# Constant matmuls in TensorE's idle stretches of a two-layer kernel on one core

## The chip, the cores and the metric

The kernel runs on one core of one Trainium2 chip. The metric is the device time of one execution in microseconds (us), as the median of several runs. Engines are named as the profile names them: PE is TensorE (PEld its weight loads), DVE is VectorE, ACT is ScalarE, POOL is GpSimd, SP issues transfers.

## The reference

Four sub-layers are applied to 2048 rows of 128 numbers, and each adds the layer norm of its result to its input:

```python
x = x + _layernorm(_L0_attn_ref(_layernorm(x), ...))   # a state-space mixer in chunks of 128 rows
x = x + _layernorm(_L0_ffn_ref(_layernorm(x), ...))    # ternary MLP: silu gate, two gelu layers, down
x = x + _layernorm(_L1_attn_ref(_layernorm(x), ...))   # causal softmax attention, one head
x = x + _layernorm(_L1_ffn_ref(_layernorm(x), ...))    # each row through the one of 8 experts that fits it best
```

The mixer multiplies, for each chunk, masked and decayed score matrices with scaled rows, carries a state from chunk to chunk, gates the result and multiplies it by an output matrix. Here the input is one sequence, so attention is over 2048 rows. The fourth sub-layer takes the argmax of eight affinities for each row, sends the row through that expert's two matrices and gates the result.

## The kernel before

The program is written by hand for the five engines: in each stage every engine has its own list of instructions, executed in order, and the lists are tied by semaphores (`wait_ge`, `then_inc`). A stage is a block, and all engines meet at its end. The stages are `project` (input projection), `decays`, `scan` (the chunks of the mixer), `mlp`, `attention` (three blocks: projections, row maxima, probabilities and sums) and `experts` (two blocks: routing, then the slots of the experts). The rows lie in 16 tiles of 128 (`NT`), in four groups of 512 for the MLP and attention (`G`).

The places that the change touches, all in TensorE's lists:

- `scan`, lines 826 to 842. `turn` transposes a chunk's B and C, `scores` multiplies them, `state_sum` sums the new state, `terms` multiplies 16 scaled blocks for each chunk. Two turns and `scores(0)` stand ahead of the loop; the loop's first `scores(1)` waits until VectorE has masked the scores of chunk 0 (`b_masked`). Behind the loop the last two chunks are turned and multiplied by the output matrix (`y_turn`, `y_multiply`), each when VectorE has gated it (`b_gated`).
- `mlp`, lines 1037 to 1106. `turn(0)` transposes the first group once VectorE has normalised it; `up(0, ...)` makes four column blocks of the gated layer in two PSUM buffers, so that the third block (`m == 2`) waits until VectorE is done with the first (`d_gated`). Matrices are split into a high and a low part, each product is three passes. GpSimd makes one of the low parts at line 1184, VectorE the other two at line 1232.
- `attention`, first block, lines 1347 to 1374: for each group, four transposes (`turn`), then queries, keys and values.
- `attention`, second block, lines 1456 to 1473: TensorE scores 40 chunks into eight banks, VectorE reads the maximum of each (`chunk_read`), joins them and cuts them into three parts (`max_cut`), TensorE transposes these, ScalarE copies them back (line 1495).
- `experts`, first block, lines 1646 to 1675: transposes and eight-column affinity products, then the one-hot sums, the counts, and sixteen products that number the slots (line 1673). VectorE works out the slots from the counts in many small steps (lines 1751 to 1792).
- `experts`, second block, lines 1832 to 1874: GpSimd gathers the rows of a slot (line 1961), TensorE turns them, `up` and `down` multiply them, GpSimd writes the results back (line 1971).

Of the kernel before, what the change touches and what calls it, by code (L numbers as in the profile page):

```python
# [28 lines left out]
P = 128  # L29
T = 2048  # L30
D = 128
NT = T // P
# [83 lines left out]
class Program:  # L116
# [110 lines left out]
    def tiles(self, n):  # L227
        return range(NT)[self.half(n)]

# [420 lines left out]
def scan(p):  # L650
# [3 lines left out]
    S = p.sem  # L654
    with ExitStack() as s:
# [11 lines left out]
        pt = p.ps(s, "bct_psum", [P, 512])  # L667
        bank = p.ps(s, "score_psum", [P, 512])
# [5 lines left out]
        p_y = p.ps(s, "y_psum", [P, 512])  # L674
# [93 lines left out]
        def _(t):  # L768
# [9 lines left out]
            def scores(c):  # L778
                p.after(t, "b_turned_out", c)

                p.after(t, "b_masked", c - 1)
                p.after(t, "b_state", c - 1)
                for r in range(R):
                    ins = nc.tensor.matmul(pg[:, r * P:(r + 1) * P], bct[:, c % 3, r, :], bct[:, c % 3, R, :], start=True, stop=True)
                ins.then_inc(S("b_scores"), 1)
# [42 lines left out]
            scores(0)  # L828
            t.wait_ge(S("w_out_in"), 16)
# [10 lines left out]
            for c in (NT - 2, NT - 1):  # L840
                y_turn(c, c % 2)
                y_multiply(c)
# [126 lines left out]
def mlp(p):  # L969
# [6 lines left out]
    with ExitStack() as s:  # L976
# [26 lines left out]
        def hidden(g, m):  # L1003

            return FB * g + m + 1 + LEAD
# [28 lines left out]
        def _(t):  # L1034
# [10 lines left out]
            def up(g, blocks):  # L1045
                t.wait_ge(S("d_xt_out"), g + 1 + LEAD)
                for m in blocks:

                    t.wait_ge(S("d_gated"), hidden(g, m - 2))
                    for bank, name in ((pa, "w1"), (pb, "w2")):  # L1050
                        lo = columns[name] + m * P
                        for n, (wp, xp) in enumerate(passes):
                            ins = nc.tensor.matmul(bank[:, m % 2, :], w_parts[wp][:, lo:lo + P], xt_parts[xp][:], start=(n == 0), stop=(n == 2))
                    ins.then_inc(S("d_up"), 1)
# [32 lines left out]

            turn(0)
            t.wait_ge(S("weights_low"), 1)
# [201 lines left out]
def attention(p):  # L1291
# [8 lines left out]
    with ExitStack() as s:  # L1300
# [16 lines left out]
        with ExitStack() as b:  # L1317
# [28 lines left out]
            def _(t):  # L1346
# [7 lines left out]

                turn(0)
                t.wait_ge(S("att_in"), 80)
                for g in range(G):
                    if g < G - 1:
                        turn(g + 1)
# [86 lines left out]
        with ExitStack() as b:  # L1446
# [8 lines left out]
            def _(t):  # L1455
# [12 lines left out]

                t.wait_ge(S("max_cut"), 1)
# [120 lines left out]
def experts(p, out):  # L1590
# [7 lines left out]
    with ExitStack() as s:  # L1598
# [27 lines left out]
        with ExitStack() as b:  # L1626
# [18 lines left out]
            def _(t):  # L1645
# [16 lines left out]

                t.wait_ge(S("one_hot"), 1)
# [4 lines left out]

                t.wait_ge(S("tile_hot"), 1)
# [131 lines left out]
        with ExitStack() as b:  # L1801
# [27 lines left out]
            def _(t):  # L1829
# [33 lines left out]
                t.wait_ge(S("owners_ready"), 1)  # L1863
                turn(0, 0)
# [169 lines left out]
```

## Time and profile before

| | |
|---|---|
| median of 3 runs | 646.41 us (643.94 to 646.47) |
| the profiled execution | 646.58 us |
| its span, first to last instruction | 644.7 us |
| TensorE busy | 516.4 us, 80% of the span |
| VectorE busy | 404.4 us, 63% |
| GpSimd busy | 270.1 us, 42% |
| ScalarE busy | 239.0 us, 37% |
| mean granted clock of TensorE | 0.892 |

### The profile page before, as it was taken

Reading aid. Unit: us, or ns where it says so; the run is one execution under the profiler, and the core shown is the slowest. Engines: PE = TensorE matmul, PEld = TensorE weight load, DVE = VectorE, ACT = ScalarE, POOL = GpSimd, SP = SyncE. Lnnn points to the kernel's source line nnn. Section 1 sums busy time; section 2 is a strip of 40 time slices with the busy share of each in tenths; the row PEclk is TensorE's granted clock in tenths of the full one; section 3 lists DMA queues with packets and bytes.
Section 4 is the critical chain, followed back from the end, with each engine's and each line's share of the span. In section 5 each row is a group of like instructions: output and inputs, shape, how many; then the busy total and the mean of one; then the engine's idle time right before and its main releaser. Section 6 shows DMA issues by size and latency. Waiting matters only on the chain. (4 is left out here: it accounts for less than half of the span.)

```text
span 644.7 us, 8312 instructions
## 1 busy us (share of the span) xinstructions
PE 516.4 (80%) x2607; PEld 416.9 (65%) x2607; DVE 404.4 (63%) x969; ACT 239.0 (37%) x564; POOL 270.1 (42%) x273
## 2 busy tenths in 40 slices
PE   4966716999999999667899999978789887389840
PEld 2633315888888787445688887856679876388740
DVE  4539986989888998575444526168922535545437
ACT  3772600131222323136422344442047647044433
POOL 0005741678787877446323252330002001267733
PEclk9988857999999999868999999978969895598985
DMA  7000010000000000050000000060000002111222
GB/s 251 3 0 0 0 41 1 2 0 1 1 1 2 0 1 1 1 163 2 0 2 0 0 0 0 0 266 4 0 1 2 0 8 73 37 43 50 54 79 81
DMA packets 17430, 18.84 MB, mean 29 GB/s; under 512 B 4240, under 2 KB 14608, under 8 KB 17008
## 3 DMA queue, kind: packets, MB, share of 16 engines
q1 hardware_dynamic: 15920, 15.36, 7.2%
q0 software_dynamic: 1472, 3.02, 1.8%
q8 instruction: 18, 0.29, 0.2%
q14 instruction: 20, 0.16, 0.1%
HBM read 14.77 MB, written 3.60 MB: 29 GB/s over the span
## 5 line engine op out<-in xcount | busy, mean ns | idle before, releaser
L819 PE MATMUL terms_psum<-x_scaled,scores 128*128 128x256 f32 x512 | 115.7, 380 | 1.2 <-DVE terms L913 1.2
L819 PEld LDWEIGHTS terms_psum<-x_scaled,scores 128*128 128x128 f32 x512 | 95.2, 191 | 13.1 <-issue 1.4
L691 POOL TENSOR_TENSOR x_scaled<-x_heads,source_scale 128x512 f32<-128x512 f32 x62 | 67.0, 1111 | 9.0 <-PEq L145 9.0
L272 POOL TENSOR_TENSOR x_res<-x_res,layer_out 128x128 f32<-128x128 f32 x48 | 22.9, 507 | 105.0 <-ACT layer_out L265 104.8
L1069 PE MATMUL hidden_psum<-hidden_high,mlp_weights_high 128*128 128x512 f32 x128 | 51.8, 405 | 7.7 <-ACT gelu_out L1140 3.6
L1069 PE MATMUL hidden_psum<-hidden_low,mlp_weights_high 128*128 128x512 f32 x128 | 50.4, 394 | 0.0
L1069 PE MATMUL hidden_psum<-hidden_high,mlp_weights_low 128*128 128x512 f32 x128 | 50.4, 394 | 0.0
L886 DVE TENSOR_TENSOR terms<-terms_psum,target_scale 128x768 f32<-128x768 f32 (+1 forms) x32 | 34.7, 1086 | 18.8 <-PE terms_psum L824 18.8
L682 POOL TENSOR_TENSOR terms<-terms 128x768 f32<-128x768 f32 x15 | 27.3, 1817 | 45.2 <-DVE terms L886 45.2
L691 DVE TENSOR_TENSOR x_scaled<-x_heads,scale_psum 128x512 f32<-128x512 f32 x75 | 46.0, 680 | 0.0
L1886 ACT ACTIVATE expert_hidden<-slot_up_psum,slot_vecs 128x128 f32<-128x128 f32 x92 | 26.3, 368 | 46.0 <-PE slot_up_psum L1845 46.0
L1530 PE MATMUL v_sum<-v_rows,probs 128*128 128x129 f32 x272 | 39.6, 289 | 2.2 <-ACT probs L1576 2.1
L1530 PEld LDWEIGHTS v_sum<-v_rows,probs 128*128 128x128 f32 x272 | 37.2, 201 | 5.2 <-ACT probs L1576 3.0
L857 DVE TENSOR_TENSOR scores<-score_psum,level_mask 128x2048 f32<-128x2048 f32 x16 | 36.4, 2277 | 3.5 <-issue 3.4
L1171 POOL TENSOR_TENSOR hidden_low<-silu_product,hidden_high 128x512 fp32r<-128x512 f32 x16 | 20.6, 1288 | 42.6 <-DVE hidden_high L1227 42.6
L1961 POOL DMA_INDIRECT slot_rows<-rows,slot_source x23 | 23.0, 1001 | 30.8 <-POOLq L1626 24.1
L1069 PEld LDWEIGHTS hidden_psum<-hidden_high,mlp_weights_high 128*128 128x128 f32 x128 | 24.4, 191 | 15.3 <-ACT gelu_out L1140 5.0
L1845 PE MATMUL slot_up_psum<-slot_turned,slot_weights 128*128 128x128 f32 x184 | 28.4, 303 | 6.9 <-DVE slot_turned L1906 6.6
L1177 POOL TENSOR_TENSOR hidden_low<-gelu_out,hidden_high 128x512 fp32r<-128x512 f32 x16 | 20.9, 1307 | 29.4 <-DVE hidden_high L1237 29.3
L1219 DVE SCALAR_TENSOR_TENSOR silu_part<-silu_part,w_psum 128x512 f32<-128x512 f32 x16 | 10.9, 684 | 33.5 <-ACT silu_part L1129 33.5
L1845 PEld LDWEIGHTS slot_up_psum<-slot_turned,slot_weights 128*128 128x128 f32 x184 | 24.6, 209 | 9.8 <-DVE slot_turned L1906 9.4
L736 ACT ACTIVATE layer_out<-y_psum 128x128 f32<-128x128 f32 x16 | 4.4, 278 | 68.8 <-PE y_psum L805 68.8
(297 smaller groups left out, 1205.7 us busy)
## 6 DMA issues: line engine op xcount, KB each, us to landing
expert_w<-in_ew1T SPq DMA_DIRECT2D x1, 2048.0 KB, 8.9
expert_w<-in_ew2T SPq DMA_DIRECT2D x1, 2048.0 KB, 13.3
x_res<-in_L_attn_x SPq DMA_DIRECT2D x4, 256.0 KB, 3.7
level_mask<-in_level_masks SPq DMA_DIRECT2D x1, 1024.0 KB, 9.8
mlp_late_weights<-in_h1T SPq DMA_DIRECT2D x1, 1024.0 KB, 5.2
mlp_late_weights<-in_h2T SPq DMA_DIRECT2D x1, 1024.0 KB, 8.9
rows<-payload SPq DMA_DIRECT2D x2, 512.0 KB, 3.2
layer_out<-routed SPq DMA_DIRECT2D x4, 256.0 KB, 3.9
```

Source lines behind the costliest of these rows:

```text
L272: self.nc.gpsimd.tensor_tensor(self.x[:, c, :], self.x[:, c, :], self.ao[:, c, :], ALU.add).then_inc(self.sem("x_added"), 1)
L682: engine.tensor_tensor(tm[:, k, 0:3, :], tm[:, k, 0:3, :], tm[:, k, 4:7, :], ALU.add).then_inc(S("b_half"), 1)
L691: return engine.tensor_tensor(heads(xs[:, k, level, :]), heads(p.xb[:, c, :]), e, ALU.mult)
L819: nc.tensor.matmul(p_terms[:, l, :], gm[:, k, j, r, :], xs[:, k, j, r * DI:(r + 1) * DI], start=(n == 0), stop=(n == len(parts) - 1))
L857: nc.vector.tensor_tensor(gm[:, k, :, :, :].rearrange("p l r m -> p l (r m)"), pg.unsqueeze(1).to_broadcast([P, LEV + 1, R * P]), p.gmask[ ...
L886: return nc.vector.tensor_tensor(tm[:, k, lo:hi, :].rearrange("p l (h q) -> p l h q", q=HD), p_terms[:, lo + 1:hi + 1, :].rearrange("p l ( ...
L1069: ins = nc.tensor.matmul(ph[:, m % 2, :], w_parts[wp][:, lo:lo + P], h[l][hp][:, kk, :], start=(kk == 0 and n == 0), stop=(kk == FB - 1 an ...
L1177: nc.gpsimd.tensor_tensor(h[1][1][:, m, :], gelu_out[:, m % 2, :], h[1][0][:, m, :], ALU.subtract).then_inc(S("d_gelu_low"), 1)
L1530: ins = nc.tensor.matmul(sums[j][:, 0:D + 1], probs[:, n % 4, j * P:(j + 1) * P], val[:, kb, :], start=(kb == 0), stop=(kb == TG * g + j))
L1845: ins = nc.tensor.matmul(ph[:, k, m * P:(m + 1) * P], weights[:, q % 4, m * P:(m + 1) * P], xst[:, k, :], start=True, stop=True)
L1886: ins = nc.scalar.activation(hid[:, k, m * P:(m + 1) * P], ph[:, k, m * P:(m + 1) * P], ACT.Relu, bias=own[:, q, D + 2 + m:D + 3 + m])
L1961: g.indirect_dma_start(xs[:, n, :], None, p.rows, bass.IndirectOffsetOnAxis(ap=take[:, n:n + 1], axis=0)).then_inc(S(f"slot_in{n % 8}"), 16)
```

## The change

A new function multiplies the identity with two of the constant matrices (256 columns) into a PSUM bank that is free at that point, n times. No engine waits for these products and nothing reads them. It is called at eleven places of TensorE's lists; two of them need a new wait for the bank to be free (`chunk_read`, `iota_out`), one has a wait for another bank (`b_turned_out`). The loop over the last two chunks of the scan is written out.

```diff
+    def fill(self, bank, n):
+        for _ in range(n):
+            self.nc.tensor.matmul(bank[:, 0:2 * P], self.ident, self.const[:, 1:3, :].rearrange("p j d -> p (j d)"), start=True, stop=True)
@@ scan
             scores(0)
+            p.fill(p_y, 8)
             t.wait_ge(S("w_out_in"), 16)
...
-            for c in (NT - 2, NT - 1):
-                y_turn(c, c % 2)
-                y_multiply(c)
+            y_turn(NT - 2, 0)
+            y_multiply(NT - 2)
+            p.after(t, "b_turned_out", NT - 1)
+            p.fill(pt, 6)
+            y_turn(NT - 1, 1)
+            y_multiply(NT - 1)
@@ mlp, in up
+                    if isinstance(g, int) and g == 0 and m == 2:
+                        p.fill(ph[:, 0, :], 3)
                     t.wait_ge(S("d_gated"), hidden(g, m - 2))
@@ mlp
+            p.fill(ph[:, 0, :], 2)
             turn(0)
+            p.fill(ph[:, 0, :], 2)
             t.wait_ge(S("weights_low"), 1)
@@ attention, projections
+                spare = pv[:, 1, :, :].rearrange("p j d -> p (j d)")
+                p.fill(spare, 4)
                 turn(0)
                 t.wait_ge(S("att_in"), 80)
                 for g in range(G):
+                    if g == 0:
+                        p.fill(spare, 1)
                     if g < G - 1:
                         turn(g + 1)
@@ attention, row maxima
+                t.wait_ge(S("chunk_read"), len(chunks) - 7)
+                p.fill(banks[len(chunks) % 8], 6)
                 t.wait_ge(S("max_cut"), 1)
@@ experts, routing
+                t.wait_ge(S("iota_out"), 1)
+                p.fill(pi, 1)
                 t.wait_ge(S("one_hot"), 1)
...
                 nc.tensor.matmul(pc[:, 0:E], p.ones, share[:], start=True, stop=True).then_inc(S("counted"), 1)
+                p.fill(pi, 6)
                 t.wait_ge(S("tile_hot"), 1)
@@ experts, slots
                 t.wait_ge(S("owners_ready"), 1)
+                p.fill(pd[:, 0, :], 3)
                 turn(0, 0)
```

## Rows read from the trace of the kernel before

**Rows 1.** The page: granted clock in 40 equal slices, in tenths.

```profile
PEclk9988857999999999868999999978969895598985
```

**Rows 2.** Busy time by stretch (start:end length; PE, PEld, DVE, ACT, POOL; clock, DMA share, GB/s).

```profile
101.90:105.60 3.70, 3.67 (x12) 2.25 (x13) 0.48 (x1) 0.00 (x0) 0.00 (x0) 0.50 0.02 4
...
425.00:430.10 5.10, 4.55 (x11) 2.64 (x12) 4.92 (x17) 3.21 (x7) 2.77 (x5) 0.50 0.91 369
...
468.70:472.40 3.70, 3.62 (x16) 2.69 (x16) 0.00 (x0) 1.76 (x3) 0.00 (x0) 0.50 0.00 0
473.20:477.50 4.30, 4.22 (x17) 4.05 (x18) 0.00 (x0) 2.75 (x4) 0.00 (x0) 0.50 0.00 0
...
552.20:555.90 3.70, 3.58 (x16) 3.49 (x16) 2.62 (x7) 0.00 (x0) 0.00 (x0) 0.50 0.02 4
...
562.40:566.00 3.60, 3.60 (x18) 3.60 (x18) 1.82 (x5) 1.14 (x4) 2.52 (x3) 0.50 0.24 55
```

**Rows 3.** The same view: two pauses and what followed, two stretches of the router.

```profile
293.10:294.60 1.50, 0.00 (x0) 0.00 (x0) 1.41 (x11) 1.19 (x1) 1.26 (x1) 1.00 0.00 0
294.60:297.00 2.40, 2.39 (x10) 1.99 (x11) 2.12 (x3) 1.92 (x6) 1.07 (x1) 1.00 0.04 10
...
298.30:300.50 2.20, 0.00 (x1) 0.00 (x0) 0.48 (x1) 2.17 (x4) 2.20 (x6) 0.99 0.00 0
300.50:303.80 3.30, 3.26 (x8) 2.58 (x9) 0.86 (x2) 0.57 (x1) 2.79 (x3) 0.50 0.00 0
...
534.00:541.00 7.00, 7.00 (x35) 6.33 (x35) 3.24 (x18) 3.21 (x13) 0.00 (x0) 0.50 0.01 2
546.70:552.20 5.50, 0.02 (x1) 0.00 (x0) 4.89 (x22) 1.16 (x2) 0.00 (x0) 0.50 0.35 99
```

**Rows 4.** Instructions in order (start, us, engine line op, count, idle before): 256-column passes.

```profile
52.68 1.06 PE L183 MATMUL angle_psum<-d_mt,consts 128*128 128x256 f32 x2
53.54 2.02 PE L183 MATMUL angle_psum<-turns_of,consts 128*128 128x256 f32 x6
...
105.59 7.21 PE L819 MATMUL terms_psum<-x_scaled,scores 128*128 128x256 f32 x32
```

**Rows 5.** Instructions in order: the second scores of the scan.

```profile
101.93 1.19 PE L784 MATMUL score_psum<-bc_turned 64*128 64x128 f32 x4 [8.26 <-DVE scores L857]
```

**Rows 6.** Instructions in order: the end of the scan.

```profile
270.09 0.69 PE L799 MATMUL y_psum<-consts,y_gated 128*128 128x128 f32 x2 [3.78 <-DVE y_gated L878]
...
271.82 0.64 DVE L194 BATCH_NORM_AGGREGATE x_moments<-x_row_stats 128x2 f32<-128x6 f32 x8
```

**Rows 7.** Instructions in order: what the third block of the MLP waits for.

```profile
280.93 4.53 POOL L1184 TENSOR_TENSOR mlp_weights_low<-mlp_late_weights,mlp_weights_high 128x2048 fp32r<-128x2048 f32 x1 [16.06 <-ACT mlp_weights_high L1115]
...
283.22 2.53 DVE L1227 CAST hidden_high<-silu_product 128x512 fp32r<-128x512 f32 x1
```

**Rows 8.** Instructions in order: the start of attention.

```profile
423.24 0.30 ACT L208 ACTIVATE x_rstd<-x_moments,act_bias 128x4 f32<-128x4 f32 x1 [3.83 <-PEq L976]
...
425.06 1.12 PE L1352 MATMUL att_xt_psum<-consts,att_xn 128*128 128x128 f32 x4 [3.95 <-DVE att_xn L294]
...
427.55 1.91 PE L1364 MATMUL q_psum<-att_xt,w_q_k 128*128 128x512 f32 x2
```

**Rows 9.** Instructions in order: the maxima transposed and copied back.

```profile
468.74 3.62 PE L1472 MATMUL score_bank<-consts,max_parts 128*68 128x128 f32 x16 [5.21 <-DVE max_parts L1489]
469.84 0.59 ACT L1495 ACTIVATE q_high_max<-score_bank 4x512 fp32r<-4x512 f32 x1 [28.30 <-PE score_bank L1472]
```

**Rows 10.** Instructions in order: VectorE around the sixteen products of the router.

```profile
551.42 2.49 DVE L1779 TENSOR_TENSOR row_hot<-row_numbers,slot_float 128x512 fp32r<-128x512 f32 x4
...
555.93 0.18 DVE L1790 CAST slot_source<-numbers_psum 128x23 uint32<-128x23 f32 x1 [1.01 <-PE numbers_psum L1673]
```

**Rows 11.** Instructions in order: the first expert slots.

```profile
561.13 0.45 PE L1836 MATMUL slot_psum<-consts,slot_rows 128*128 128x128 f32 x1 [5.30 <-DMA slot_rows<-rows,slot_source]
...
568.52 1.00 POOL L1971 DMA_INDIRECT routed<-slot_out,slot_target  x1 [2.99 <-DVE slot_out L1923]
```

## The prediction

> **What bounds the kernel now.** I read the page first: busy shares by engine, then the granted clock of TensorE in forty slices [rows 1]. The clock is full (1.00, that is 2.4 GHz) for most of the span and falls to its lower level (0.50, 1.2 GHz) wherever one stage ends and the next begins. TensorE works through long stretches without a pause, so a stretch that it does at 0.50 can lengthen the run. The second view is the busy time by stretch, cut at the places where the change puts its matmuls [rows 2]. In each of the six stretches there the engine is nearly solid and the clock stands at 0.50. Their busy times are 3.67, 4.55, 3.62, 4.22, 3.58 and 3.60 us. At 1.00 the same passes take about half, so at most 11.6 us is in play if all of it lay on the path, and it doesn't. The third view is what the engine did before the clock moved [rows 3]: a pause of 1.5 us before 294.6 left it at 1.00; a pause of 2.2 us before 300.5 lost it, and 3.3 us of solid work then ran at 0.50. The 3.67 and 4.22 us of solid work of [rows 2] also passed before the clock rose. So the questions of this change are, for each place, whether its matmuls are long enough to raise the clock, whether the pause that is left behind them loses it again, and whether they end before the real work is due.
>
> **The price of one fill.** A fill is a product of the identity with 256 columns of constants in f32, two passes of 128x256. At 0.50 two such passes start 0.86 us ahead of the next (52.68 to 53.54); at 1.00 thirty-two take 7.21 us, 0.225 each [rows 4]. A fill costs 0.86 us low and 0.45 us full. No fill signals anything; only TensorE's own queue stands behind it. Neither the PSUM banks nor the constants are waited for by others, and the three waits added (turned-out of the last chunk, 33 of 40 maxima read, row numbers copied) are met before TensorE reaches them or while it has nothing else.
>
> **Part 1, start of the scan (8 fills).** TensorE is idle for 8.26 us until 101.93 [rows 5], while VectorE scales the first chunk and masks its scores. Eight fills from 93.67 last 6.9 us if low throughout, to 100.6, and less if the clock rises on the way; they delay nothing. The 3.67 us behind them [rows 2] would give back up to 1.8, and the scan after it is TensorE's own chain, so that would reach the end. But if the clock rises after some 3.5 us, the last eight passes need only 1.8 and the fills end at 99 to 99.5, which leaves a pause of 2.5 to 3 us. By [rows 3] a pause of 2.2 can lose the clock. Bounds 0 and -1.8; I take -1.0, the middle.
>
> **Part 2, end of the scan (6 fills).** They start at the full clock in a pause of 3.78 us [rows 6], last 2.7 and leave about 1.1, less than the kept 1.5. The last two steps of y, the first 0.69 us [rows 6], then run at the full clock and save an estimated 0.7 us. But the block's end also needs the moments of x, which VectorE has at 272.46 (271.82 + 0.64) [rows 6], whatever TensorE does; ScalarE's root behind them began late by only 0.2. I take -0.2.
>
> **Part 3, start of the MLP (2, 2 and 3 fills).** Low, the first two need 1.7 us, about the time until the first transposes are due; the second two run while VectorE copies the transposes out. With the clock up, the first two column blocks would end some 2 us earlier, but nobody can use that: the third block waits for VectorE's cast, which ended at 285.75 (283.22 + 2.53) and is long, I read, because GpSimd's subtraction ran until 285.46 (280.93 + 4.53) [rows 7]. So an earlier end of the first blocks only lengthens the pause before 285.8, and three fills of 1.3 us at its front leave over 2 us of it. Bounds +0.3 (a late second pair) and -1.3 (the rest of the first group at full clock); I take 0.
>
> **Part 4, start of attention (4 fills, then 1).** TensorE is idle for 3.95 us until 425.06, and the block can start about 423.24, by ScalarE's first instruction [rows 8]. Eight passes at 1.00 last 1.8 us and just fit; all eight low last 3.44, to 426.7, and the first transposes come 1.6 us late. What is behind pays back: from 427.55 [rows 8] to the end of the stretch at 430.1 solid low work lies on TensorE's path, 1.3 us of gain. Bounds +1.6 and -1.3. The fill itself is solid work ahead of the dense part, so a late start comes with an earlier rise; I take -0.7.
>
> **Part 5, the row maxima (6 fills).** TensorE has scored all chunks 5.21 us before the cut maxima come at 468.74 [rows 9]. Six fills at full clock last 2.7 us, to 466.2, and leave 2.5, which by [rows 3] is more likely lost than kept. If kept, the sixteen transposes (3.62 low) fall to the pace of ScalarE's four copies of 0.59 [rows 9], a gain of 1.0; the scores behind them (4.22) give at most 2.1 more, but only if the clock survives the transposes and the block's change. Rows speak against that: from 534 to 541 transposes and eight-column products fill all 7.00 us and the clock stays at 0.50 [rows 3]. Bounds 0 and -3.1; I take -0.5.
>
> **Part 6, the router (1 and 6 fills).** The single one, 0.9 us, ends before the one-hot product. The six start about 546.7, when the counts are multiplied and TensorE falls idle for 5.5 us [rows 3], and last 5.2 us low, to 551.9, with VectorE's long chain of small steps as cover. This is solid work longer than any rise in [rows 2, 3] needed, with no pause behind it. The sixteen products at 552.2 (3.58 low) would then keep up with VectorE, which makes their rows until 553.91 (551.42 + 2.49) [rows 10]; they end about 554.5 instead of 555.83, and VectorE's copy of the slot sources, now at 555.93 [rows 10], comes after its own small steps at about 555.0. Everything after waits for that copy. Bounds 0 and -0.9; I take -0.9.
>
> **Part 7, the experts (3 fills).** TensorE waits until 561.13 for the first gathered rows [rows 11]. Three fills from about 557.3 last 2.6 us low and end by 560: no delay, but shorter than the solid 3.3 us that [rows 3] show still low, and a transpose or two lies between them and the 3.60 us of first products [rows 2]. These are worth 1.6 (half, less the wait for the second tile): GpSimd, which writes the results back, waits 2.99 us for the first of them before 568.52 [rows 11], so what is gained ahead of it isn't taken by GpSimd. Bounds 0 and -1.6; I take -0.4.
>
> **The sum.** -1.0 - 0.2 + 0 - 0.7 - 0.5 - 0.9 - 0.4 = -3.7 us. The profiled execution took 646.58 us around a span of 644.7; the median of the three runs, 646.41, is 0.17 less, and I make the forecast from it: 642.7 us. About 0.5% (3.2 us, to 643.2) is what a measurement of this kernel can tell from no change.
>
> **The rivals.** *The clock is kept everywhere.* Then the outer bounds add up: 1.8 + 0.2 + 1.3 + 1.3 + 3.1 + 0.9 + 1.6 = 10.2 us, 636.2. For it speaks that the pauses left are near those of [rows 3] that were kept; against it, that they range from 1 to 3 us and one of 2.2 was lost. The Trainium skill, "TensorE: Matmul & The Clock Gate", section "Why this matters for your kernels", warns only of idle gaps beyond about 3 us; by that rule nearly every pause left here would be harmless and this rival would win. The loss after 2.2 us disagrees. The same page, in Part 1 on the clock gate, puts the cost of the ramp below 1% of a typical span, against this change; that would cap the gain at an estimated 6.4 us, and the 23 us of low work of [rows 2] say that here it may be more.
>
> *The clock is raised and lost again.* The fills end early, the pause left behind them loses the clock and the work starts low as before. Only the router, where nothing is left, keeps its 0.9; with 0.2 from the scan's end, 0.3 from the scan's start and 0.5 spread over the others it is -1.9: 644.5. For it speaks the row of 2.2 us, against it that a clock lost late is regained sooner.
>
> *The fills stand in the way.* At the start of attention the clock may already be low when they begin. There is room for 1.8 us, eight full passes; each low pass beyond costs 0.2, all eight 1.6. It decides if the clock doesn't rise by 427.55, so that the solid work isn't paid back. If constants multiplied by an identity don't count as work for the clock at all, which no row shows, this happens at each place and only the delays are left: 1.6 here and 0.3 at the MLP, 648.3.
>
> **Chances.** The forecast 0.54, with a range of its own of 641.0 to 644.4; all kept 0.16; lost again 0.23; in the way 0.07. Two thirds of the forecast's and all of the second case's chance lie below 643.2: faster 0.52. Slower than 649.6 needs more than the last case's price: 0.03. The rest, 0.45, is no difference. For 8 in 10 I leave out the last case and the lower half of all kept: 638.5 to 646.0.
>
> **What would show it.** After: the stretch after 101.9 at 1.00 or with a short low part; the tail's step of 0.69 us shorter; the first transposes of attention late but the dense part full; the maxima's transposes still mostly low; the sixteen router products ending with VectorE's rows; GpSimd's wait for the first result shorter. I am wrong if the solid stretches stay at 0.50 behind the fills, or if the first transposes of attention come 1.6 us late with no shorter part after.

## The result, and the profile after

The changed kernel takes 637.23 us in the median (636.81 to 638.63), the kernel before 646.44 beside it (643.94 to 647.08): a ratio of 0.987 (95% interval 0.984 to 0.989), 9.2 us less. A second set of executions of both gave 638.48 against 646.65, again 0.987 (0.985 to 0.989). The forecast was 642.7, its range 638.5 to 646.0: the direction was right, the gain more than twice as large.

The profiled execution took 637.62 us around a span of 635.8. The page, to be read beside [rows 1]:

```profile
span 635.8 us, 8479 instructions
...
PE 528.6 (83%) x2691; PEld 424.2 (67%) x2691; DVE 405.4 (64%) x969; ACT 238.4 (37%) x564; POOL 269.4 (42%) x273
...
PEclk9997858999999999989999999999989996699985
```

TensorE is busy for 12 us longer and yet the run is 9 us shorter. Of these lines the clock line is the one that could account for it; an experiment below tests that. The clock still falls between the decays and the scan (slices 4 to 7), at the MLP's start, at the maxima and in the router, but in fewer slices. The stretches of [rows 2], where the same work lies now (the last three columns are granted clock, DMA share, GB/s):

```profile
103.00:106.70 3.70, 3.69 (x15) 2.65 (x16) 1.85 (x1) 0.48 (x1) 0.00 (x0) 0.71 0.02 4
424.60:428.50 3.90, 3.47 (x17) 2.11 (x17) 3.80 (x12) 3.09 (x7) 2.17 (x4) 1.00 0.89 353
466.40:470.00 3.60, 3.52 (x16) 2.74 (x16) 0.01 (x1) 1.76 (x3) 0.00 (x0) 0.53 0.00 0
470.90:474.00 3.10, 2.76 (x20) 2.53 (x20) 0.00 (x0) 2.50 (x4) 0.00 (x0) 1.00 0.02 5
546.50:549.60 3.10, 2.76 (x16) 2.49 (x16) 2.81 (x9) 0.00 (x0) 0.00 (x0) 0.78 0.00 0
555.80:558.00 2.20, 2.20 (x18) 1.92 (x17) 1.58 (x5) 1.08 (x5) 1.67 (x2) 1.00 0.23 60
```

All six stood at 0.50 before. Three are now at 1.00. Two, at the scan's start (0.71) and at the router's products (0.78), begin at 1.00 and fall on the way; only the transposes of the row maxima (0.53) are nearly as low as they were. In order of time (start, us, engine line op, count, idle before), the fills (L233) and what answers [rows 5, 6, 8 to 11]:

```profile
94.68 5.20 PE L233 MATMUL y_psum<-consts 128*128 128x256 f32 x16
103.01 0.68 PE L789 MATMUL score_psum<-bc_turned 64*128 64x128 f32 x4 [3.14 <-DVE scores L866]
...
105.31 7.94 PE L824 MATMUL terms_psum<-x_scaled,scores 128*128 128x256 f32 x30
...
270.98 0.44 PE L804 MATMUL y_psum<-consts,y_gated 128*128 128x128 f32 x2 [1.19 <-DVE y_gated L887]
...
422.77 1.97 PE L233 MATMUL v_psum<-consts 128*128 128x256 f32 x8 [2.15 <-PEq L985]
424.58 0.66 PE L1365 MATMUL att_xt_psum<-consts,att_xn 128*128 128x128 f32 x4
...
466.46 3.52 PE L1491 MATMUL score_bank<-consts,max_parts 128*68 128x128 f32 x16 [2.54 <-DVE max_parts L1508]
470.90 0.47 PE L1532 MATMUL turned_bank<-q_high_low,k_high 128*128 128x512 f32 x1 [0.92 <-PEq L1463]
...
546.59 2.76 PE L1695 MATMUL numbers_psum<-tile_hot,row_hot 128*128 128x46 f32 x16 [0.91 <-DVE row_hot L1801]
...
555.82 2.14 PE L1867 MATMUL slot_up_psum<-slot_turned,slot_weights 128*128 128x128 f32 x16
...
560.50 0.99 POOL L1994 DMA_INDIRECT routed<-slot_out,slot_target  x1 [1.48 <-DVE slot_out L1946]
```

The scan begins full (0.68 for four passes that took 1.19) and loses the clock behind its pause of 3.14 us (30 of the 32 terms take 7.94). The scan's tail takes 0.44 for 0.69, attention's first transposes 0.66 for 1.12. The sixteen products of the router take 2.76 us where they took 3.58, the experts' first products 2.14 where they took 3.62, and GpSimd waits 1.48 us for its first result where it waited 2.99.

**Where the time went.** For this table the start of one and the same instruction was read in each trace (at 420.83 the MLP's last matmul). An entry is the change in length of the stage between two such instructions against the trace of before, in us. "again" is the changed kernel's second trace; a dot marks a stage in which that kernel has no fill. The kernels of the later columns are explained below.

| stage, in times of before | forecast | after | again | scan, MLP only | attention only | experts only | maxima only | projections only | long | more | cover | pruned |
|---|---|---|---|---|---|---|---|---|---|---|---|---|
| to the second scores, 101.93 | | +1.08. | +0.42. | +1.16. | +1.13. | +0.17. | +0.70. | +0.64. | +1.68. | +0.96 | +0.00. | +0.66. |
| first terms of the scan, to 113.27 | -1.0 | -0.19 | -0.25 | -0.15 | +0.58. | +0.31. | +0.70. | +0.52. | -1.83 | -1.82 | -0.20 | -1.83 |
| scan, to 271.26 | -0.2 | -0.26 | -0.25 | -0.26 | -0.18. | -0.01. | -0.01. | -0.10. | -0.25 | -0.26 | -0.26 | -0.24 |
| MLP to its third block, 285.80 | 0 | +0.13 | +0.05 | +0.02 | 0.00. | 0.00. | 0.00. | -0.05. | +0.10 | +0.04 | +0.67 | +0.08 |
| rest of the MLP, to 420.83 | | -1.24. | +0.17. | -1.08. | -2.67. | +0.20. | -2.69. | -2.66. | +0.06. | -1.39. | -1.43 | -2.69 |
| start of attention, to 431.45 | -0.7 | -1.77 | -0.71 | -0.39. | -0.71 | +0.06. | 0.00. | -0.72 | -0.71 | -0.71 | -1.46 | -1.45 |
| projections, chunk scores, to 468.74 | | -0.03. | +0.03. | +1.29. | +0.04. | -0.01. | -0.03. | +0.04. | +0.02. | -1.45 | -1.21 | -1.52 |
| maxima turned, first scores, to 478.74 | -0.5 | -1.73 | -1.74 | -1.63. | -1.84 | +0.03. | -3.18 | -1.89. | -3.18 | -3.19 | -3.19 | -3.19 |
| probabilities, to 530.48 | | -1.66. | -1.61. | -0.01. | -1.67. | -0.02. | +0.02. | -1.64. | 0.00. | -0.70 | -0.70 | -1.63 |
| router, to the first gather, 558.11 | -0.9 | -0.82 | -0.82 | -0.02. | -0.01. | -0.57 | -0.01. | -0.01. | -0.58 | -0.98 | +1.49 | -0.99 |
| experts to the first result, 568.52 | -0.4 | -1.53 | -1.58 | 0.00. | +0.38. | +0.31 | -0.13. | +0.32. | -1.51 | +0.15 | -0.46 | +0.44 |
| experts, to the last result, 622.14 | | -0.64. | -0.43. | -0.68. | -0.60. | -0.37. | -0.01. | -0.50. | -0.22. | -0.86. | -0.92. | -0.86. |
| sum | -3.7 | -8.66 | -6.72 | -1.75 | -5.55 | +0.10 | -4.64 | -6.05 | -6.42 | -10.21 | -7.67 | -13.22 |

Two things are to be seen. Of the 8.66 us of the first trace 6.17 are in the stages with fills (for 3.7 forecast) and 3.57 in stages without any; 1.08 were lost up to the second scores, nearly all of it before the first fill, with the input's transfers. And a stage without a fill isn't at zero: the rest of the MLP stands anywhere from +0.20 to -2.69, the maxima at 0.0 or at -1.6 to -1.9, the probabilities at 0.0 or at -1.6.

### The profile page after: what moved, and what is told of

Same layout as the page of the kernel before. It is cut to its first block and busy times, and to the rows that moved or that the text cites. A ratio compares the mean times of both kernels' runs of the same rounds, so it can differ in the third digit from the quotient of the medians.

```text
span 635.8 us, 8479 instructions
## 1 busy us (share of the span) xinstructions
PE 528.6 (83%) x2691; PEld 424.2 (67%) x2691; DVE 405.4 (64%) x969; ACT 238.4 (37%) x564; POOL 269.4 (42%) x273
## 5 line engine op out<-in xcount | busy, mean ns | idle before, releaser
L1549 PE MATMUL v_sum<-v_rows,probs 128*128 128x129 f32 x272 | 37.5, 278 | 2.5 <-ACT probs L1595 2.5
L1549 PEld LDWEIGHTS v_sum<-v_rows,probs 128*128 128x128 f32 x272 | 35.0, 191 | 5.5 <-ACT probs L1595 3.5
L1867 PE MATMUL slot_up_psum<-slot_turned,slot_weights 128*128 128x128 f32 x184 | 26.1, 285 | 7.5 <-DVE slot_turned L1929 6.9
L1867 PEld LDWEIGHTS slot_up_psum<-slot_turned,slot_weights 128*128 128x128 f32 x184 | 22.3, 191 | 10.9 <-DVE slot_turned L1929 10.2
```

What stands on the lines that cost most here:

```text
L1549: ins = nc.tensor.matmul(sums[j][:, 0:D + 1], probs[:, n % 4, j * P:(j + 1) * P], val[:, kb, :], start=(kb == 0), stop=(kb == TG * g + j))
L1867: ins = nc.tensor.matmul(ph[:, k, m * P:(m + 1) * P], weights[:, q % 4, m * P:(m + 1) * P], xst[:, k, :], start=True, stop=True)
```

## The experiments

The medians below come with the ratio to the kernel before on the same chip; "gain" is that ratio made into us of 646.5.

**The fills made narrow.** Each pass multiplies 8 columns in place of 256; all else stands.

```diff
-            self.nc.tensor.matmul(bank[:, 0:2 * P], self.ident, self.const[:, 1:3, :].rearrange("p j d -> p (j d)"), start=True, stop=True)
+            self.nc.tensor.matmul(bank[:, 0:8], self.ident, self.const[:, 1, 0:8], start=True, stop=True)
```

> All fills at their places and in their numbers, but with 8 columns in place of 256: the same waits and instructions, hardly any work in the array. If the gain comes through the granted clock, nothing is left of it: within 1 us of before, 645.5 to 647, and the stretches behind the fills at 0.50 again. If it comes from something else that the fills bring (instructions fetched earlier, the rewritten tail, the added waits), it stays at 637 to 640.

Measured: 646.99 us, ratio 1.001 (0.999 to 1.003): no gain. The start of attention in its trace:

```profile
423.18 1.82 PE L233 MATMUL v_psum<-consts 128*128 128x8 f32 x8 [2.15 <-PEq L985]
424.98 1.12 PE L1365 MATMUL att_xt_psum<-consts,att_xn 128*128 128x128 f32 x4
...
427.41 1.91 PE L1381 MATMUL q_psum<-att_xt,w_q_k 128*128 128x512 f32 x2
```

TensorE is busy with fills up to the first transposes here too, but these take 1.12 us as in [rows 8], the queries 1.91; in the changed kernel 0.66 and 1.02. So the added instructions, the new waits and the new order give nothing by themselves: the gain comes with the granted clock, which the narrow fills don't raise. They also occupy TensorE for less time than full ones where the clock is low: the same eight passes at full width took 3.48 us in a trace shown below. So this run does not tell the width of the fills from the time they fill.

**One part alone.** Only the fills of the scan and the MLP (parts 1 to 3), only those of attention (4 and 5), only those of the experts (6 and 7). Each is the changed kernel with the other calls taken out, for instance:

```diff
-                p.fill(spare, 4)
...
-                    if g == 0:
-                        p.fill(spare, 1)
...
-                t.wait_ge(S("chunk_read"), len(chunks) - 7)
-                p.fill(banks[len(chunks) % 8], 6)
```

> Only the fills of the scan and the MLP are kept (8, 6, 2, 2, 3). If the gain lies stage by stage, as the two traces put it when the same instructions are set beside each other, this half gives 0.2 us at the scan's start and 1.3 us from the scan's end to the first hidden layer: about 645.0 us, -1.5 against before. If the stages help each other (a clock kept in one stage is kept in the next), it gives clearly less than that, within 0.5 us of before. By the sum on record (1.0 + 0.2 + 0) it would be -1.2, but with 1.0 of it at the scan's start and none in the MLP; the trace tells these two apart.

> Only the fills of attention are kept (4, 1 and 6). Stage by stage the traces give 1.8 us for the projections and 1.8 us around the row maxima: -3.5, about 642.9 us. By the sum on record it would be -1.2, about 645.2. If the stages help each other, under 1 us.

> Only the fills of the router and of the experts are kept (1, 6 and 3). Stage by stage the traces give 0.8 us in the router and 1.5 us ahead of the first result: -2.4, about 644.0 us. By the sum on record -1.3, about 645.1. If the three groups sent together (e1, e2, e3) sum to some -7.4, the rest of the measured -9.2 lies at places without fills; if they sum to -9 or more, the groups hold all of it.

Measured: scan and MLP 644.93 us, 0.998 (0.996 to 1.000), gain 1.6; attention 641.77, 0.994 (0.991 to 0.996), gain 4.1; experts 646.02, 0.999 (0.997 to 1.001), gain 0.9 and not told from none. Together 6.6 for the 8.4 to 8.6 of all parts: within the intervals they add up, and the 7.4 and 9 between which the recorded test was to decide are not told apart. The forecast had 1.2, 1.2 and 1.3. The totals of parts 1 to 3 and of 6 and 7 were about right, though in the first kernel's trace only 0.39 of 1.75 us lie in the stages with its fills. Attention is where the forecast failed.

**Attention divided.** From the kernel with attention's fills alone, those of the projections are taken out (the maxima only, part 5), or those of the maxima (the projections only, part 4):

```diff
-                p.fill(spare, 4)
...
-                        p.fill(spare, 1)
```

```diff
-                t.wait_ge(S("chunk_read"), len(chunks) - 7)
-                p.fill(banks[len(chunks) % 8], 6)
```

> Of the changed kernel only the 6 fills while the row maxima are made. They and the fills at the start of attention together gave 5.1 us. Theory that the two do separate work: 1.6 to 2.5 us of it are here (scores at full clock behind the transposes), so 644 to 645, and the other 2.6 to 3.5 belong to the start of attention. Rival, that most of the 5.1 is what the later stretches happened to keep (the pause near 511 us, 1.6 us): 645 to 646.

> Of the changed kernel only the 4 fills ahead of attention's first transposes and the 1 behind them. Theory that the parts are separate: what is left of the 5.1 us that these and the fills of the row maxima gave together, less the 2.9 us of the latter alone, so 2.2 us: 643.5 to 645, with the stretch from the first transposes to the third shorter by 1.8 to 2.4 us and the transposes ahead of it 0 to 1.5 us later. Rival, that the start of attention gives no more than the 1.3 us that was forecast as its bound and the rest was chance elsewhere: 645 to 646.

Measured: maxima only 643.76 us (640.39 to 649.50), 0.996 (0.993 to 0.999), gain 2.5; projections only 643.07 (640.12 to 645.31), 0.995 (0.992 to 0.997), gain 3.4. Both count, and both medians are above the term of the sum (0.5 and 0.7). Together they make 5.9 for the 4.1 of both at once, which the intervals allow. But a trace does not show separate work. With the projections' fills alone the maxima have no fill and a pause of 5.20 us, as in [rows 9], and yet the scores behind the transposes run full. So they do with the scan's and the MLP's fills alone, where attention has no fill at all. With the maxima's fills alone even the transposes run full, behind a pause of 2.55 us, when 2.54 lost the clock in the changed kernel. In this order:

```profile
466.41 3.37 PE L1482 MATMUL score_bank<-consts,max_parts 128*68 128x128 f32 x16 [5.20 <-DVE max_parts L1499]
470.69 0.47 PE L1523 MATMUL turned_bank<-q_high_low,k_high 128*128 128x512 f32 x1 [0.92 <-PEq L1456]
...
469.33 3.62 PE L1486 MATMUL score_bank<-consts,max_parts 128*68 128x128 f32 x16 [5.08 <-DVE max_parts L1503]
473.87 0.47 PE L1527 MATMUL turned_bank<-q_high_low,k_high 128*128 128x512 f32 x1 [0.92 <-PEq L1460]
...
467.41 1.94 PE L1481 MATMUL score_bank<-consts,max_parts 128*68 128x128 f32 x16 [2.55 <-DVE max_parts L1498]
```

Of the 6.05 us of the projections' fills alone the table has 0.72 in the stage with the fills, 1.89 at the maxima, 1.64 among the probabilities, and 2.66 in the rest of the MLP, which lies ahead of the fills; the traced execution is the fastest of that kernel's twelve. So one trace can't say what a part is worth; the medians can.

**The changed kernel again.** A second trace of the same program.

> The changed kernel once more, unaltered, for a second trace of it and for its time beside the three next. The theory that the fills work through the granted clock alone: 637 us again (636 to 639), and a sum of busy time times the missing clock near the 25 us of the first trace. The theory that much of the first trace was luck (the pause near 511 us, which has no fill, kept its clock in it and lost it in the kernel before): a trace in which that pause loses the clock, and a median 1 to 2 us higher.

Measured: 638.48 us. Three pauses that no fill touches, first as the changed kernel's first trace has them, then as the second: for two of them the matmul behind the pause, and for all three the clock of what followed:

```profile
300.15 0.50 PE L1080 MATMUL hidden_psum<-hidden_high,mlp_weights_high 128*128 128x512 f32 x1 [2.23 <-ACT gelu_out L1153]
...
316.40 0.80 PE L1080 MATMUL hidden_psum<-hidden_high,mlp_weights_high 128*128 128x512 f32 x1 [2.35 <-ACT hidden L1153]
...
300.10:302.40 2.30, 2.25 (x10) 1.87 (x11) 1.99 (x2) 0.58 (x2) 1.46 (x2) 1.00 0.00 0
316.40:319.70 3.30, 3.30 (x8) 2.65 (x9) 0.00 (x0) 0.52 (x1) 0.00 (x0) 0.52 0.02 5
507.70:511.00 3.30, 3.30 (x25) 3.12 (x26) 1.18 (x5) 2.92 (x7) 1.37 (x3) 1.00 0.00 0
```

```profile
300.63 0.67 PE L1080 MATMUL hidden_psum<-hidden_high,mlp_weights_high 128*128 128x512 f32 x1 [2.24 <-ACT gelu_out L1153]
...
318.49 0.50 PE L1080 MATMUL hidden_psum<-hidden_high,mlp_weights_high 128*128 128x512 f32 x1 [2.35 <-ACT hidden L1153]
...
300.60:303.90 3.30, 3.27 (x8) 2.62 (x9) 1.98 (x2) 0.56 (x1) 2.44 (x3) 0.53 0.00 0
318.40:321.70 3.30, 3.21 (x14) 2.67 (x15) 0.00 (x0) 0.77 (x3) 0.00 (x0) 1.00 0.02 5
509.40:512.70 3.30, 3.25 (x24) 3.08 (x25) 1.18 (x6) 2.93 (x8) 1.37 (x3) 1.00 0.00 0
```

The same two pauses, 2.23 or 2.24 and 2.35 us, in two executions of one program: behind the first the clock is kept and then lost, behind the second lost and then kept. In the eleven traces without a fill at these two places the first keeps it in six and loses it in five, the second keeps it in nine and loses it in two. The three kernels with fills in attention alone have no fill there, keep both in their traces, and are 2.66 to 2.69 us shorter in the rest of the MLP. The third pause, 2.13 us, which the rival took for luck, kept its clock again. At the start of attention the pause ahead of the fills (2.15 us in both) was kept in the first trace and lost in the second, as in the four other kernels with these fills and none behind the MLP:

```profile
423.39 3.48 PE L233 MATMUL v_psum<-consts 128*128 128x256 f32 x8 [2.15 <-PEq L985]
426.67 0.81 PE L1365 MATMUL att_xt_psum<-consts,att_xn 128*128 128x128 f32 x4
...
428.19 1.10 PE L1381 MATMUL q_psum<-att_xt,w_q_k 128*128 128x512 f32 x2
```

With fills of 3.48 us in place of 1.97 the transposes start 1.6 us later than before, and the queries run at 1.10 in place of 1.91. The length of a pause of 2 to 3 us does not settle what happens to the clock; that was the theory that came out of this trace, and the kernels with the pauses covered, at the end, test it.

**Longer fills, hardly a pause behind them.**

```diff
-            p.fill(p_y, 8)
+            p.fill(p_y, 12)
...
-                p.fill(banks[len(chunks) % 8], 6)
+                p.fill(banks[len(chunks) % 8], 10)
```

> The changed kernel with two fills longer, so that hardly a pause is left behind them: 12 in place of 8 at the start of the scan (the pause behind them was 3.14 us), 10 in place of 6 while the row maxima are made (2.54 us). Theory that the pause behind a fill is what still loses the clock: the terms of the scan's first two chunks run at full clock (7.2 to 7.4 us for 32 where the first trace of the changed kernel had 8.37), the transposes behind the row maxima take 16 x 113 ns in place of 16 x 220, and the whole gains 1 to 2.5 us: 634.7 to 636.3. Rival, that the fills get in the way when they are longer: the first term or the transposes start later by up to 0.5 us each, and the time is 637 to 638.

```profile
95.27 7.15 PE L233 MATMUL y_psum<-consts 128*128 128x256 f32 x24
103.61 0.68 PE L789 MATMUL score_psum<-bc_turned 64*128 64x128 f32 x4 [1.19 <-DVE scores L866]
...
105.59 7.07 PE L824 MATMUL terms_psum<-x_scaled,scores 128*128 128x256 f32 x32
...
462.46 4.53 PE L233 MATMUL score_bank<-consts 128*128 128x256 f32 x20
467.81 1.94 PE L1491 MATMUL score_bank<-consts,max_parts 128*68 128x128 f32 x16 [0.81 <-DVE max_parts L1508]
```

With 1.19 and 0.81 us left the clock stays: 32 terms in 7.07 us, the transposes in 1.94. The two stages give 1.83 and 3.18 us, the outer bounds of parts 1 and 5. Yet the median is 639.54, 0.989 (0.987 to 0.991), not better than the changed kernel: in its trace the pause of 2.13 us among the probabilities, kept in both traces of the change, is lost (0.00 for -1.6 in the table), the rest of the MLP is as slow as in the change's second trace (+0.06), and the second scores, which wait for VectorE and not for the fills, come 1.26 us later than there. The two stages came out as expected, the time did not.

**Fills at places without any**, on top of the longer ones: ahead of the decays (14 and 6), behind the projections (5), and in two places among the probabilities (3 each).

```diff
+            p.fill(p_next, 14)
             t.wait_ge(S("tri_in"), 32)
...
+                p.fill(pt[:, 0, :], 5)
...
+                    if (g, kb) in ((2, 3), (3, 3)):
+                        p.fill(banks[(n + 3) % 4], 3)
                     t.wait_ge(S("exp_done"), n + 1)
```

> The changed kernel with more fills, at places that had none and whose work ran low: 14 ahead of the decays' first product (an idle stretch of 8.7 us before it), 6 ahead of the wait for the values' decays (4.2 us), 5 behind the last projection of attention (2.8 us), 3 in each of two pauses behind the loading of ACT's square root among the probabilities (2.1 us). Theory that filling works wherever work in the path follows a pause: the first scan products, the first scores and the two places among the probabilities run at full clock, 1 to 4 us less than the changed kernel: 633 to 636. Rival, that other engines bound those stretches (DVE and ACT for the decays, DMA before them): the clock rises there and the time does not follow, 636.5 to 637.5.

Measured: 635.80 us, 0.983 (0.981 to 0.986), 2.7 below the changed kernel on the same chip. The fills behind the projections give 1.5: the first chunk scores run full. Those ahead of the decays give nothing: the next stage's first product starts at 91.24 us, behind an idle stretch of 12.99 us, and at 91.36 and 90.69 in the two traces of the change. Of the two among the probabilities the second covers the 2.13 us pause; the first has no such pause:

```profile
486.27 0.39 PE L1536 MATMUL turned_bank<-q_high_max,k_low 128*128 128x512 f32 x1
486.50 1.46 PE L233 MATMUL turned_bank<-consts 128*128 128x256 f32 x6
487.79 1.05 PE L1554 MATMUL v_sum<-v_rows,probs 128*128 128x129 f32 x8
```

The sums of values start 1.29 us after the fill. In the changed kernel this step comes 1.58 us after the one before, here 2.64: the fill stands in the way and all behind it is 0.9 to 1.1 us later, which is why the stage shows -0.70 and not -1.6.

**Fills for every pause**, also queued behind a stage's last work, to run while the next stage begins.

```diff
             y_multiply(NT - 1)
+            p.fill(pt, 5)
...
-                        p.fill(ph[:, 0, :], 3)
+                        p.fill(ph[:, 0, :], 6)
...
+                        if isinstance(g, int) and g == 0:
+                            if kk == 0 and m == 2:
+                                p.fill(po.rearrange("p j d -> p (j d)"), 4)
+                            if l == 0 and m == 0 and kk == FB - 1:
+                                p.fill(po.rearrange("p j d -> p (j d)"), 2)
...
             body(G - 1, False)
+            p.fill(pt, 5)
...
                 ins.then_inc(S("slots_numbered"), 1)
+                p.fill(pi, 5)
```

> The changed kernel with every pause between 1.5 and 3 us ahead of work in the path covered whole: the longer fills of the scan's start (12) and of the row maxima (10); fills queued behind the last work of a stage, so that they run while the next stage begins (5 each behind the scan, the MLP, attention's first block and the router); 6 in place of 3 ahead of the MLP's third block of hidden units, and 2, 4 and 4 in the three pauses of its first group of rows (1.55, 2.24, 2.35 us), for which that group is taken out of TensorE's loop; 3 in each of two pauses among the probabilities. Theory that a pause of about 2 to 3 us keeps the clock in one execution and loses it in another, and that covering it is what makes the gain certain: no low stretch between the MLP's third block and the router, the MLP 1.3 us shorter than in the changed kernel's second trace and the start of attention 0.5 to 1.5 us shorter, 631 to 634 us, below the kernel with more fills (635.8). Rival, that fills behind a stage's last work hold up the next stage, which waits for all engines: the first products of the MLP, of attention and of the experts start 0.5 to 1 us later each, and the time is 635 to 638.

```profile
101.93 0.68 PE L789 MATMUL score_psum<-bc_turned 64*128 64x128 f32 x4 [1.58 <-DVE scores L867]
...
104.56 8.05 PE L824 MATMUL terms_psum<-x_scaled,scores 128*128 128x256 f32 x32
...
546.65 4.09 PE L233 MATMUL iota_psum<-consts 128*128 128x256 f32 x10
551.67 1.53 PE L233 MATMUL slot_down_psum<-consts 128*128 128x256 f32 x6 [0.93 <-PEq L1656]
...
551.82 1.16 POOL L1996 DMA_INDIRECT slot_rows<-rows,slot_source  x1 [25.61 <-POOLq L1656]
```

Measured: 638.69 us, 0.987 (0.984 to 0.990), no better than the change. Not every pause came out covered: 1.58 us were left at the scan's start and 2.37 ahead of the MLP's third block, and behind both the clock fell (first terms -0.20, rest of the MLP -1.43). The rival was right about the router: its five fills start low, take 4.09 us, and GpSimd's first gather, which I read to wait for the meeting of the engines (25.61 us, to 0.15 behind TensorE's first fill of the next stage), makes the stage 1.49 us longer than before where it was 0.82 us shorter. Behind the scan the MLP's transposes are full at once and the third block comes no earlier (+0.67), since VectorE's cast sets it, as part 3 of the prediction says. Behind the MLP and the projections they pay (-1.46 for -0.71 at the start of attention, -1.21 for 0.0 in the next stage).

**The useless ones taken out again.** Seven fills ahead of the MLP's third block, none behind the scan or the router, one of the two among the probabilities.

```diff
             y_multiply(NT - 1)
-            p.fill(pt, 5)
...
                 ins.then_inc(S("slots_numbered"), 1)
-                p.fill(pi, 5)
...
-                    if (g, kb) in ((2, 3), (3, 3)):
+                    if (g, kb) == (3, 3):
```

> The kernel with the pauses covered, less the fills that its trace and that of the kernel with more fills show to cost time: none behind the scan (the MLP's first products came no earlier for them), none behind the router (the experts' first products came 1.5 us later, where the changed kernel has them 0.8 us earlier), none in the first of the two places among the probabilities (the pause there is 0.4 us, the 3 fills took 1.46 us and all behind them came 0.9 us later); and 7 in place of 6 fills ahead of the MLP's third block. It keeps the longer fills of the scan's start and of the row maxima, those behind the MLP and behind attention's first block, those in the three pauses of the MLP's first group of rows, and the 3 in the 2.1 us pause among the probabilities. Theory, stage by stage from the rows of the kernels before: against the kernel with more fills (635.8) 0.9 less among the probabilities, 0.5 to 1.3 less in the MLP, 0 to 0.7 less at the start of attention: 633 to 635. Rival, that what one stage gains is given back as waiting in the next, or that the MLP taken out of its loop costs: 635.5 to 638.

```profile
PEclk9997859999999999979999999999999995799995
...
416.93 2.32 PE L233 MATMUL mlp_xt_psum<-consts 128*128 128x256 f32 x10
419.55 1.96 PE L233 MATMUL v_psum<-consts 128*128 128x256 f32 x8 [0.30 <-PEq L985]
421.35 0.66 PE L1372 MATMUL att_xt_psum<-consts,att_xn 128*128 128x128 f32 x4
...
549.70 3.62 PE L1877 MATMUL slot_up_psum<-slot_turned,slot_weights 128*128 128x128 f32 x16
```

Measured: 632.70 us (631.12 to 634.79), 0.979 (0.977 to 0.981): 13.7 below the kernel before and some 5 below the change, slightly better than expected. From the MLP's third block to the router the clock line has no low slice left; the rest of the MLP is at -2.69, which without fills only the traces that kept both pauses had. The pause of 2.15 us ahead of attention's first fills is down to 0.30, and they run full. At the experts the first products are still at 3.62 us in this trace: what the changed kernel gained there (2.14) isn't certain either.

## Why the prediction was wrong

**What held.** Part 2 (-0.2; -0.26 and -0.25 in the two traces), part 3 for the MLP's start (0; +0.13 and +0.05) with VectorE's cast as the reason, and part 6 (-0.9; -0.82 twice): the products nearly keep up with VectorE. It was less sure than it was written, with -0.57 and -0.58 in two other kernels with the same fills; "longer than any rise in [rows 2, 3] needed" misread [rows 3], where 7.00 us of other work pass without a rise. The trade at the start of attention was read rightly as well: transposes up to 1.6 us late, an earlier rise as payment.

**Part 4, the number right, a term mis-sized.** Five of the six kernels with these fills and none behind the MLP give -0.71 or -0.72 in this stage, for -0.7. The working doesn't give that number: a delay of 1.6 against a payment of 1.3 is a loss of 0.3, and -0.7 was chosen between bounds. The second trace shows both terms. Measured from the MLP's last matmul the transposes are 1.47 us late, and 2.18 us are back by 431.45. Some 1.2 of these lie behind 427.55, as counted; 0.97 lie ahead of it, where the two groups of transposes run full and the second no longer waits for VectorE, and the sum had nothing for that. Where the clock was kept ahead of the fills, once in six, nothing was late and the stage gave 1.77, more than the bound of 1.3.

**Part 5, the step that failed.** "Rows speak against that" rested on the router's transposes and eight-column products, which stayed at 0.50 for 7.00 us. The transposes of the maxima ran low for 3.52 us, and the scores behind them full (470.90 to 474.00 at 1.00; before, 473.20 to 477.50 at 0.50): -1.73 and -1.74 in the two traces for -0.5. That the clock stayed low in one stretch was carried over to another with other instructions. But the fills ahead aren't the whole reason, for the scores ran full without a fill at the maxima in two traces (-1.63, -1.89), and low in two (the kernel before, and +0.03). The maxima's fills alone give 2.5 us by the medians (interval 0.7 to 4.3) for 0.5 forecast.

**Part 7.** Forecast -0.4 against a bound of -1.6; -1.53 and -1.58 in the two traces of the change and -1.51 with the longer fills, but +0.15 to +0.44 in three other kernels with the same three fills. Both ends of the bound occur; -0.4 is near the mean of these six (-0.62), and the traces of the change had the better end.

**Part 1, too much.** -1.0 forecast; about -0.2, the pause behind the fills (3.14 us, 1.97 in the second trace) lost the clock again, as that paragraph itself feared. The outer bound of 1.8 was exact: 1.83 where the pause was gone. And the trace of before was a good one at this place: four kernels without a fill there are 0.31 to 0.70 us longer than it, and against them the fills are worth an estimated 0.7.

**What carried the error.** One execution was read as the rule: "a pause of 2.2 can lose the clock" became, in the sum, "is more likely lost than kept", and pauses without a fill were left at their state in that execution. In the trace of before the pauses of 2.24 us ahead of 300.5 and of 2.13 us ahead of the probabilities' step at 511.7 were both lost; the second is kept in both traces of the change, and gives 1.6 us that no term of the sum contains. Against the sum, the misses that both traces share are these 1.6 us, some 1.2 at part 5 and 1.1 at part 7; part 1 gives 0.8 back, and the last experts, without a term, add 0.4 to 0.6. Part 4 and the rest of the MLP add 2.3 in the first trace and take 0.2 in the second. So the rival "the clock is kept everywhere" (636.2) came nearest by luck: not all was kept, but gains outside the fills' own stages made up for what was lost. The Trainium skill, "TensorE: Matmul & The Clock Gate", section "Why this matters for your kernels", spoke for that rival with idle gaps of some 3 us as harmless; the losses after 2.15, 2.24 and 2.35 us above disagree. The same page of the Trainium skill says in Part 1 on the clock gate that the number of matmuls at the lower clock differs between executions of one kernel. That sentence the two traces bear out, and it should have been weighed. There the Trainium skill also puts the cost of the ramp below 1% of a typical span. The change gains 1.3% and the last kernel 2.1%, so here the low stretches cost more.

**What stays open.** Why the pause ahead of the probabilities' step (2.13 us, no fill) is kept in four traces and lost in six. It was kept in four of the five traces in which the clock fell at the maxima and was back for the scores behind them, and lost in the fifth (scan and MLP only) and wherever it never fell there or came back late. With one trace for each kernel but one that is an observation, not a cause. Open as well is why the clock was back for the scores in two traces without a fill at the maxima, and with that how much of the 1.7 us there the fills have earned.

## What to carry to other kernels

A pause in front of dense TensorE work is worth covering whole: with 1.4 us or less left behind the fills the clock stayed at the scan's start and at the maxima, 1.58 us lost it once, and pauses of 2 to 3 us kept it in one execution and lost it in the next. Fill only where what follows is TensorE's own chain and the pause is longer than the fill: ahead of work that another engine sets it gave nothing, where there was hardly a pause it cost 0.9, and behind the router's last work, where I read GpSimd's first gather to wait for the meeting of the engines, the stage became 1.5 us longer. A trace shows one draw of the clock; price a low stretch from its first instruction to the point where another engine takes over, give pauses that the change doesn't touch a range too, and take what a part is worth from medians.

## What the runs showed of the hardware that was not expected

The state of the clock behind a pause isn't a property of the kernel: with identical instructions the pauses of 2.23 and 2.35 us changed places between two executions, and the kernel before ranges from 643.3 to 650.2 us over its executions, the kernel with the maxima's fills alone from 640.4 to 649.5. The last kernel's five executions lie within 3.7 us (631.1 to 634.8); five of the changed kernel lie within 2.1, so the runs don't show that covering pauses narrows the spread. And fills of 8 columns, at the same places and in the same number, gave no gain (ratio 1.001).
